# GNN kernel: one-hots of the adjacency matrix in bf16 with the edges innermost, read by TensorE with a step

## The chip, the cores and the metric

The kernel runs on one core of one Trainium2 chip. The metric is the device time of one execution in microseconds (us); the median of repeated runs is compared. "The profiled execution" is one further run that the hardware profiler recorded.

## What is computed

Four graph layers follow one another on N = 6250 nodes with 128 features and E = 106250 edges (`src`, `dst`; edges sorted by `dst`, at random in `src`). Each is `x = x + layer(relu(layernorm(x)))`. Cut to what matters here:

```python
# L0: message passing, attention, feed-forward
msg = (Xn @ msg_w + msg_b)[dst]
agg = segment_sum(msg, src)                 # sum over the edges of each source node
X = X + relu(((1 + eps) * Xn + agg) @ lin_w + lin_b)
e = tanh((Xn @ Wq)[src] + (Xn @ Wk)[dst]); alpha = softmax over the edges of one src
X = X + segment_sum(alpha * ((Xn @ Wy + b)[dst] + e @ We + b), src); X = X + ffn(X)
# L1: segment_sum(edge_attr, src), three dense layers with batch norm
# L2: segment_sum(h[src], dst), products with W_self, W_inter
# L3: segment_sum((nodes @ Wm)[src], dst), a GRU cell, a layer norm
```

The sums of L0 by `src` and of L2 and L3 by `dst` need only how many edges join each pair of nodes. The kernel writes these counts once as a dense matrix A (6272 x 6272, bf16) into DRAM (`atab`) and reads it back three times.

## The kernel before

**Sizes.** The nodes are padded to NB = 49 blocks of 128. GLO = 32 is the number of windows of a destination block (GD = 4 nodes each), HALF = 16 windows make a "half", KEYS = NB * GD = 196 is the width of one product, GRP = NB * GLO = 1568.

**Before the stage.** DVE sorts the edges into blocks by counting (`bucket`, `ranks`), makes fields of each edge, and counts degrees (`degrees`). POOL meanwhile scatters edge data to DRAM (`payload`) by indirect DMAs, ten to a lot (L632), 830 in all; it goes on with this through the two stages below. GpSimd then gathers for each window 128 consecutive edges (`att`/`oh_f`, 32 indirect DMAs), PE turns them (L1730) and ACT writes them from PSUM into two f32 tables, `fw1` (source block and low bits of dst, a number below 196) and `fw2` (place of the source in its block, below 128). Column b * 32 + g of a table holds the edges of one window, one to a partition; ACT's copy writes with a step of 32 elements (helper line L1377, 128x392).

**The adjacency stage** (`adjacency` in the vector, tensor and scalar blocks) has 49 turns b of two halves h. For each half

* DVE makes two one-hots in bf16: `bkey` (L878, 16 windows x 196 keys, compares `iota_ps` with `fw1`) and `blo` (L880, 16 x 128, compares with `fw2`). The iota is f32 in PSUM, `fw1`/`fw2` are f32 in SBUF and stand still along the innermost dimension. The two halves have buffers of their own: h = 0 in `big`, h = 1 in `arena` (`q_f`). DVE waits on `b_ps` until PE is through with the buffer's last use, which is two halves back.
* PE multiplies for each of the 16 windows `blo` (stationary, 128 columns) with `bkey` (moving, 196 columns), L1747, into PSUM at `n % 2 * 1024 + j * 256`: four products are a set, and two sets have room. A set waits on `b_ev`, that is until ACT has emptied the set two back.
* ACT casts a set (4 x 196 = 784 columns) to bf16 into `stage[i]` (`evict`, helper line L1377), 4 sets a half. After 8 sets its queue issues the DMA of 1568 KB to `atab` (L1429). There are two stages; `evict` waits on `s_stage`.

The one-hots of one window lie one after another, so both of PE's operands are contiguous:

```python
bkey = [v_[:, 0:HALF * KEYS].rearrange("p (g k) -> p g k", k=KEYS) for v_ in bhots]
ins = m.matmul(ps[:, at_:at_ + KEYS], blo[h][:, s_ * SETG + j, :],
               bkey[h][:, s_ * SETG + j, :], start=True, stop=True)
```

**After the stage.** `by_src`: DVE splits the features into bf16 parts (L910 to L913), ACT's queue reads A back in 98 transposing DMAs (L1443, `att<-atab`), and PE multiplies (L1795, 1911 products, for each piece a wait for its DMA). Then payload lots are summed (L1842, L1053), then the nodes, attention, and the later layers. Two other users of A read it untransposed (L1761). A helper `over(v, n)` repeats a row n times by a step of 0, `along(v, w)` repeats each element w times innermost. POOL, the SP queue and the two table users keep their program order whatever the stage does; the order of each engine's work is written out by hand, and only semaphores join the engines.

Of the kernel before, what the change touches and what calls it, by code (L numbers as in the profile page):

```python
# [23 lines left out]
BF16 = mybir.dt.bfloat16  # L24
ALU = mybir.AluOpType
# [3 lines left out]
P = 128  # L29
# [38 lines left out]
GRP = NB * GLO  # L68
KEYS = NB * GD
# [5 lines left out]
HALF = GLO // 2  # L75
SETG = 4
# [40 lines left out]
def gnn_kernel(nc, x, src, dst, edge_attr, chunk_numbers, const, weights, rows, out):  # L117
# [4 lines left out]
    with ctx:  # L122
        def sb(name, shape, dt=F32):
            return ctx.enter_context(nc.sbuf_tensor(name, shape, dt))

        def sem(name):
            return ctx.enter_context(nc.semaphore(name))
# [16 lines left out]
        big = sb("big", [P, 2 * NP])  # L144
# [13 lines left out]
        q_f = arena[:, A_Q:A_Q + NB * ATTN]  # L158
# [44 lines left out]
        ps = ctx.enter_context(nc.psum_tensor("ps", [P, 8 * 512], F32))  # L203

        def c_(n, lo=0, hi=None):
            a, w = CONST[n]
            return cst[:, a + lo:a + (w if hi is None else hi)]

        def w_(n, lo=0, hi=None):
            a, w = WEIGHTS[n]  # L210
            return wts[:, a + lo:a + (w if hi is None else hi)]
# [5 lines left out]
        def over(v, n):  # L217

            return v.unsqueeze(1).to_broadcast([P, n, v.shape[1]])

        def along(v, w):

            return v.unsqueeze(2).to_broadcast([P, v.shape[1], w])
# [13 lines left out]
        def at(t, q):  # L237

            lo, hi_ = HALVES[q]
            return bass.ds(t * GB + lo, hi_ - lo)  # L240
# [40 lines left out]
        o = NP  # L281
# [27 lines left out]
        def window(g):  # L309
            return wins[g >= FIRST][:, g - FIRST * (g >= FIRST)]  # L310

        fw1 = big[:, o:o + GRP]
        fw2 = big[:, o + GRP:o + 2 * GRP]
        inside = big[:, o + 2 * GRP:o + 3 * GRP]
        member = q_f[:, 0:GRP]


        bhots = [v_[:, 0:HALF * (KEYS + P) // 2].bitcast(BF16) for v_ in (big[:, o + 2 * GRP:2 * NP], q_f)]
        bkey = [v_[:, 0:HALF * KEYS].rearrange("p (g k) -> p g k", k=KEYS) for v_ in bhots]
        blo = [v_[:, HALF * KEYS:HALF * (KEYS + P)].rearrange("p (g s) -> p g s", s=P) for v_ in bhots]  # L320
        stage = [att[:, i * NP // 2:(i + 1) * NP // 2].bitcast(BF16) for i in range(2)]


# [30 lines left out]
        psC = ps[:, 3072:4096]  # L354
        psT = ps[:, 1024:1024 + BT * 64].bitcast(BF16)
        MCOL = 7 * 512
        iota_ps = ps[:, MCOL:MCOL + 2 * P]
        one_ps = ps[:, MCOL + 2 * P:MCOL + 2 * P + 1]
        hi_ps = ps[:, 2048:2048 + EC]
        csum_ps = [ps[:, i * 512:(i + 1) * 512] for i in range(3)]  # L360

# [21 lines left out]
        S = {n: sem(n) for n in names}  # L383
# [310 lines left out]
        def _(dve):  # L694
            chain = Chain(dve, dve_step)
            v = nc.vector
# [174 lines left out]

            def adjacency():

                with dve.Fori(0, NB) as b:
                    for h in range(2):
                        dve.wait_ge(S["b_ps"], b * (2 * SETS) + (h + 1) * SETS)
                        at_ = b * GLO + h * HALF
                        v.tensor_tensor(bkey[h], over(iota_ps[:, 0:KEYS], HALF),  # L878
                                        along(fw1[:, bass.ds(at_, HALF)], KEYS), ALU.is_equal)
                        v.tensor_tensor(blo[h], over(iota_ps[:, 0:P], HALF),  # L880
                                        along(fw2[:, bass.ds(at_, HALF)], P), ALU.is_equal).then_inc(S["b_hot"], 1)
                dve.wait_ge(S["b_ps"], (2 * NB + 2) * SETS)
                for i in range(2):
                    dve.wait_ge(s_stage[i], 16 + 16 * (NB // 2 + (i < NB % 2)))
# [140 lines left out]
            chain.end(NG)  # L1025
            windows()
            adjacency()
            for t in range(NG):
                split(xn1[:, t * GB:(t + 1) * GB, :], hsp[:, t * GB:(t + 1) * GB, :, :], g3(aggT[:, 0:GW]))\
# [164 lines left out]
            with dve.Fori(0, NG) as t:  # L1194
# [8 lines left out]
                for q in range(2):  # L1203
                    lo, hi_ = HALVES[q]
                    g, hg = at(t, q), hst[:, at(t, q), :]
# [7 lines left out]
                for q in range(2):  # L1213
                    lo, hi_ = HALVES[q]
                    g, hg = at(t, q), hst[:, at(t, q), :]
# [71 lines left out]
            with dve.Fori(0, NG) as t:  # L1287
# [6 lines left out]
                for q in range(2):  # L1294
                    lo, hi_ = HALVES[q]
                    g = at(t, q)
# [348 lines left out]
        def _(pe):  # L1645
            m = nc.tensor
            ident = c_("ident")

            def turnT(src_, dst_, q, n=P):

                for j in range(*HALVES[q]):
                    ins = m.transpose(dst_[0:n, j * P:(j + 1) * P], src_[:, j * n:(j + 1) * n], ident)  # L1652
                return ins
# [9 lines left out]
            def feats(dst_, pairs, q):  # L1663

                lo, hi_ = HALVES[q][0] * P, HALVES[q][1] * P
                for i, (l, r) in enumerate(pairs):
                    ins = m.matmul(dst_[:, lo:hi_], l, r(lo, hi_), start=i == 0, stop=i == len(pairs) - 1)  # L1667
                return ins

            def part(v):  # L1670
                return lambda l, r: v[:, l:r]
# [65 lines left out]
            def adjacency():  # L1737

                with pe.Fori(0, NB) as b:
                    for h in range(2):  # L1740
                        pe.wait_ge(S["b_hot"], b * 2 + (h + 1))
                        for s_ in range(SETS):
                            n = h * SETS + s_
                            pe.wait_ge(S["b_ev"], b * (2 * SETS) + (n + 1))
                            for j in range(SETG):
                                at_ = n % 2 * 1024 + j * 256
                                ins = m.matmul(ps[:, at_:at_ + KEYS], blo[h][:, s_ * SETG + j, :],  # L1747
                                               bkey[h][:, s_ * SETG + j, :], start=True, stop=True)
                            ins.then_inc(S["b_ps"], 1)

            def by_dst(n):
# [72 lines left out]
            m.matmul(psC[:, 64:64 + D], chb[:, :], w_("Wg"), start=True, stop=True).then_inc(S["g_out"], 1)  # L1824
            windows()
            adjacency()
            by_src()

            pe.wait_ge(S["s_free"], WFREE)
            with pe.Fori(0, BATCHES // LOTS) as turn:  # L1830
                for h in range(LOTS):
                    bt = turn * LOTS + h
                    if h % 2 == 0:
                        at_ = None
                        pe.load(pregs, places[:, bass.ds(bt * BT, RING)])
                        at_ = [pe.snap(r, min_val=0, max_val=3 * WSPAN + (HALFB - 1) * WSTEP) for r in pregs]
                    pe.wait_ge(s_oh, bt + 1)
                    pe.wait_ge(s_pay[h], pay_in(h, turn))
                    for k in range(BT):
                        if k % HALFB == 0:  # L1840
                            pe.wait_ge(S["w_clear"], bt * 2 + (k // HALFB + 1))
                        m.matmul(ps[:, bass.ds(at_[h % 2 * BT + k], SW)], lot_hot(h)[:, k, :], lot_pay(h)[:, k, 0:SW],  # L1842
                                 start=False, stop=True, skip_group_check=True).then_inc(S["s_ps"], 1)
# [87 lines left out]
            with pe.Fori(0, NG) as t:  # L1931
# [12 lines left out]
                for q in range(2):  # L1944
                    pe.wait_ge(S["n2_Tc"], t * 6 + (q + 3))
                    for k in range(2):
                        ins = feats(psB[:, 1024 * k:], [(w_("w1", k * P, (k + 1) * P), part(T[1]))], q)
# [14 lines left out]
            for i in (1, 2):  # L1962
# [4 lines left out]
                with pe.Fori(0, NG) as t:  # L1967
# [3 lines left out]
                    for q in range(2):  # L1971
                        ins = feats(psB, [(chb[:, :], f)], q)
                    ins.then_inc(S["l1_mm"], 1)
            with pe.Fori(0, NG) as t:
                pe.wait_ge(S["n3_o"], t + 1)
                pe.wait_ge(S["n3_hs"], t + 1)
                for q in range(2):
                    ins = turnT(temps[0], psA, q)
# [52 lines left out]
            for t in range(NG):  # L2031
# [4 lines left out]
                for q in range(2):  # L2036
                    pe.wait_ge(S["n5_Tc"], t * 2 + q + 1)
                    for k in range(2):
                        ins = feats(psB[:, 1024 * k:], [(w_("ih", k * D, (k + 1) * D), part(T[0])),
                                                        (w_("hh", k * D, (k + 1) * D), part(T[1]))], q)  # L2040
# [111 lines left out]
```

## Time and profile before

| | us |
|---|---|
| median of 3 runs | 4825.6 (4824.74 to 4828.51) |
| the profiled execution, its own time | 4826.27 |
| its span, first to last instruction | 4824.4 |
| adjacency stage, first one-hot to the last DMA issue | 522 to 1068 |
| `by_src`, first to last product (L1795) | 1082.6 to 1530 |

PE is TensorE's matmul, PEld its weight load (it overlaps PE), DVE VectorE, ACT ScalarE, POOL GpSimd, SP the queue of SyncE. In a view of waits or in a timeline, `[2.24 <-DVE big L880]` says that the engine had been idle for 2.24 us and that the instruction of L880 ended the wait. Granted clock 1.0 is 2.4 GHz and 0.5 is 1.2 GHz.

### The profile page before, as it was taken

The numbers are of one execution on the slowest core, as the hardware profiler recorded it, in microseconds if no ns is written. First come the engines' busy times: TensorE is split into PE (matmuls) and PEld (weight loads), VectorE is DVE, ScalarE is ACT, GpSimd is POOL, SyncE is SP. The second block draws the span as 40 slices with busy tenths as digits, with TensorE's granted clock in tenths as the row PEclk, the third lists the DMA queues.
The fourth block names the chain that finished last, engine by engine and source line by source line (L and its number), as shares of the span: only waits on it lengthen the run. The fifth ranks groups of instructions, "written<-read, shape, count | busy, mean of one in ns | idle before, by whom it ended". The sixth has DMA issues, their size and how long they took to land.

```text
span 4824.4 us, 66043 instructions
## 1 busy us (share of the span) xinstructions
PE 3134.7 (65%) x17742; PEld 2173.0 (45%) x17743; DVE 2787.5 (58%) x6105; ACT 1245.5 (26%) x2573; POOL 1783.4 (37%) x1964
## 2 busy tenths in 40 slices
PE   0021455548898775577777777755536998489986
PEld 0011233333344774466666666643314555355543
DVE  8998999991002996566666666655562002620037
ACT  0001455540001442244444444432210001200023
POOL 3777777777400000277777777700000000000000
PEclk9999755559999998678887777766668999699998
DMA  4332577779997771122222222320005663146610
GB/s 116 94 108 83 171 249 248 248 252 240 252 198 174 202 203 46 52 77 76 75 75 75 75 75 74 73 21 11 8 15 170 197 198 98 67 160 200 200 61 19
DMA packets 674621, 607.53 MB, mean 126 GB/s; under 512 B 347482, under 2 KB 611839, under 8 KB 668040
## 3 DMA queue, kind: packets, MB, share of 16 engines
q1 hardware_dynamic: 284804, 303.11, 21.4%
q10 hardware_dynamic: 317828, 158.22, 12.3%
q0 software_dynamic: 71936, 145.53, 11.1%
q8 instruction: 29, 0.48, 0.0%
q14 instruction: 24, 0.20, 0.0%
HBM read 370.25 MB, written 159.44 MB: 110 GB/s over the span
## 4 chain that ended last, share of the span: by engine, by line
PE 42%; DVE 32%; issue 14%; DVEq 4%; DMA 4%; ACT 2%; POOL 1%; ACTq 0%; SPq 0%; POOLq 0%
PE ps L1761 16%; PE ps L1907 7%; PE ps L1795 6%; DMA att<-atab 4%; DVE arena L878 3%; DVE big L878 3%; DVE arena L1115 3%; PE ps L1667 2%; PE ps L1659 2%; PE ps L1842 2%; PE ps L1886 2%; DVE arena L800 2%; PE ps L1652 2%; DVE big L753 1%; DVE bns L789 1%
## 5 line engine op out<-in xcount | busy, mean ns | idle before, releaser
L579 POOL DMA_INDIRECT arena<-ky_table,idx x590 | 577.4, 979 | 918.0 <-issue 880.2
L632 POOL DMA_INDIRECT payload<-arena,sidx x830 | 808.7, 974 | 257.2 <-issue 189.3
L1761 PE MATMUL ps<-arena 128*128 128x385 bf16 (+1 forms) x2450 | 422.9, 328 | 56.3 <-DVE st L1314 32.4
L1795 PE MATMUL ps<-att,arena 128*128 128x512 bf16 (+1 forms) x1911 | 403.6, 373 | 58.9 <-DMA att<-atab 57.6
L1761 PE MATMUL ps<-arena,big 128*128 128x385 bf16 (+1 forms) x2352 | 402.7, 326 | 0.0
L1157 DVE TENSOR_TENSOR big<-big,ps 128x193 f32 x792 | 281.9, 356 | 182.3 <-PE ps L1907 85.4
L1652 PE MATMUL ps<-cst,arena 128*128 128x128 f32 (+1 forms) x588 | 133.5, 389 | 364.5 <-DVE arena L800 118.1
L1377 ACT ACTIVATE att<-ps 128x784 bf16<-128x784 f32 x392 | 301.6, 821 | 249.9 <-PE ps L1747 249.9
L1377 ACT ACTIVATE arena<-ps 128x1280 f32<-128x1280 bf16 (+3 forms) x229 | 180.6, 799 | 718.3 <-PE ps L2010 442.7
L1907 PE MATMUL ps<-arena 128*128 128x193 f32 x1180 | 357.8, 452 | 1.7 <-DVE big L1157 1.6
L1761 PEld LDWEIGHTS ps<-arena 128*128 128x128 bf16 x2450 | 239.7, 98 | 223.6 <-issue 37.2
L579 POOL DMA_INDIRECT big<-ky_table,idx x290 | 279.4, 963 | 94.2 <-issue 79.8
L1795 PEld LDWEIGHTS ps<-att,arena 128*128 128x128 bf16 x1911 | 182.0, 99 | 280.4 <-DMA att<-atab 40.6
L1761 PEld LDWEIGHTS ps<-arena,big 128*128 128x128 bf16 x2352 | 228.9, 97 | 157.7
L1907 PEld LDWEIGHTS ps<-arena 128*128 128x128 f32 x1180 | 270.7, 261 | 27.7 <-issue 21.6
L1842 PE MATMUL ps<-arena 128*128 128x129 f32 x1760 | 231.3, 293 | 73.5 <-ACT ps L1377 54.7
L1516 ACT ACTIVATE arena<-arena,wexp 128x128 f32<-128x128 bf16 x880 | 276.2, 388 | 5.7
L1652 PEld LDWEIGHTS ps<-cst,arena 128*128 128x128 f32 (+1 forms) x588 | 95.5, 193 | 398.4 <-DVE arena L800 127.4
L1886 PEld LDWEIGHTS ps<-arena 128*128 128x128 f32 x1760 | 252.2, 224 | 35.8 <-issue 35.7
L1886 PE MATMUL ps<-arena 128*128 x1760 | 246.2, 304 | 27.2 <-issue 25.6
L923 DVE TENSOR_REDUCE big<-ps 128x384 f32 (+1 forms) x98 | 54.7, 558 | 361.8 <-PE ps L1761 361.8
L1842 PEld LDWEIGHTS ps<-arena 128*128 128x128 f32 x1760 | 219.7, 205 | 85.5 <-issue 84.5
(311 smaller groups left out, 4950.5 us busy)
## 6 DMA issues: line engine op xcount, KB each, us to landing
arena<-atab SPq DMA_DIRECT2D x98, 800.0 KB, 4.3
atab<-att ACTq DMA_DIRECT2D x49, 1568.0 KB, 5.8
big<-atab SPq DMA_DIRECT2D x98, 768.0 KB, 4.3
arena<-payload SPq DMA_DIRECT2D x88, 655.0 KB, 4.5
arena<-in_edge_attr SPq DMA_DIRECT2D x83, 640.0 KB, 4.9
payload<-arena,sidx POOLq DMA_INDIRECT x831
arena<-ky_table,idx POOLq DMA_INDIRECT x590
ky_table<-arena SPq DMA_DIRECT2D x7, 672.0 KB, 3.5
```

The costliest lines, as they stand in the source:

```text
L579: pool.indirect_dma_start(out=to, out_offset=None, in_=table, in_offset=bass.IndirectOffsetOnAxis(ap=idx[:, k:k + 1], axis=0)).then_inc(s_ ...
L632: pool.indirect_dma_start(out=payload, out_offset=bass.IndirectOffsetOnAxis(ap=sidx[:, h * BT + k:h * BT + k + 1], axis=0), in_=ring[:, h ...
L878: v.tensor_tensor(bkey[h], over(iota_ps[:, 0:KEYS], HALF), along(fw1[:, bass.ds(at_, HALF)], KEYS), ALU.is_equal)
L1157: ins = v.tensor_tensor(a, a, p, ALU.add)
L1377: return a.activation(out_, in_, ACT.Copy)
L1516: a.activation(ahot[h][:, k, :], abit[h][:, k, :], ACT.Copy, scale=wexp[:, k:k + 1])\
L1652: ins = m.transpose(dst_[0:n, j * P:(j + 1) * P], src_[:, j * n:(j + 1) * n], ident)
L1761: ins = m.matmul(ps[:, i * 512:i * 512 + w], pieces[i][q][:, h, :], hspw[:, k, 0:w], start=k == 0, stop=k == NB - 1)
L1795: ins = m.matmul(ps[:, lo:hi_], hsp[:, b, s_, :], turned[i % PB][:, lo:hi_], start=b == 0 and s_ == 0, stop=b == NB - 1 and s_ == 2)
L1842: m.matmul(ps[:, bass.ds(at_[h % 2 * BT + k], SW)], lot_hot(h)[:, k, :], lot_pay(h)[:, k, 0:SW], start=False, stop=True, skip_group_check= ...
L1886: ins = m.matmul(ps[:, k * ATTN:(k + 1) * ATTN], onehotT[:, k * P:(k + 1) * P], q, start=True, stop=True)
L1907: m.matmul(ps[:, pair_at(h, k):pair_at(h, k) + AGW], ahot[h][:, k, :], arows[h][:, k, ATTN:ATTN + AGW], start=True, stop=True).then_inc(S[ ...
```

## The change

`fw1` and `fw2` become bf16: they take the first half of the room they had, and ACT's copy and the three instructions of `windows` on `fw2` go by the new type. The one-hots are laid out with the key outside and the 16 windows innermost. The iota comes from a new table `steps` in PSUM banks 4 to 7, bf16, 196 x 16, each number 16 times, made once by two DVE instructions ahead of the loop. All three operands of a comparison are then bf16 and contiguous innermost; `fw1`/`fw2` are repeated by a step of 0 outside. `blo` takes the first 128 of the 196 numbers. PE reads both its operands with a step of 16 elements (32 bytes). `iota_ps` and `one_ps` move by 64 columns to make room. No semaphore changes.

```diff
-        fw1 = big[:, o:o + GRP]
-        fw2 = big[:, o + GRP:o + 2 * GRP]
+        fw1 = big[:, o:o + GRP // 2].bitcast(BF16)
+        fw2 = big[:, o + GRP:o + GRP + GRP // 2].bitcast(BF16)
...
-        bkey = [v_[:, 0:HALF * KEYS].rearrange("p (g k) -> p g k", k=KEYS) for v_ in bhots]
-        blo = [v_[:, HALF * KEYS:HALF * (KEYS + P)].rearrange("p (g s) -> p g s", s=P) for v_ in bhots]
+        bkey = [v_[:, 0:HALF * KEYS].rearrange("p (k g) -> p k g", g=HALF) for v_ in bhots]
+        blo = [v_[:, HALF * KEYS:HALF * (KEYS + P)].rearrange("p (s g) -> p s g", g=HALF) for v_ in bhots]
...
+        steps = ps[:, 2048:2048 + HALF * KEYS // 2].bitcast(BF16).rearrange("p (k g) -> p k g", g=HALF)
...
+                twice = q_f[:, GRP:GRP + KEYS]
+                chain(v.tensor_copy(twice.bitcast(BF16).rearrange("p (k e) -> p k e", e=2), along(c_("iota", 0, KEYS), 2)))
+                chain(v.tensor_copy(ps[:, 2048:2048 + HALF * KEYS // 2].rearrange("p (k g) -> p k g", g=HALF // 2),
+                                    along(twice, HALF // 2)))
...
-                        v.tensor_tensor(bkey[h], over(iota_ps[:, 0:KEYS], HALF),
-                                        along(fw1[:, bass.ds(at_, HALF)], KEYS), ALU.is_equal)
-                        v.tensor_tensor(blo[h], over(iota_ps[:, 0:P], HALF),
-                                        along(fw2[:, bass.ds(at_, HALF)], P), ALU.is_equal).then_inc(S["b_hot"], 1)
+                        v.tensor_tensor(bkey[h], steps, over(fw1[:, bass.ds(at_, HALF)], KEYS), ALU.is_equal)
+                        v.tensor_tensor(blo[h], steps[:, 0:P, :], over(fw2[:, bass.ds(at_, HALF)], P), ALU.is_equal)\
+                            .then_inc(S["b_hot"], 1)
...
-                                ins = m.matmul(ps[:, at_:at_ + KEYS], blo[h][:, s_ * SETG + j, :],
-                                               bkey[h][:, s_ * SETG + j, :], start=True, stop=True)
+                                ins = m.matmul(ps[:, at_:at_ + KEYS], blo[h][:, :, s_ * SETG + j],
+                                               bkey[h][:, :, s_ * SETG + j], start=True, stop=True)
```

VectorE's instructions around the head of the stage's loop, before (L868 is the last of `windows` on the tables, L874 the loop's branch, `big` and `arena` the one-hots of the two halves):

```order
L868 TENSOR_REDUCE st<-arena 128x1
L870 TENSOR_SCALAR wide<-ps 1x1
L874 UNCONDITIONAL_BRANCH
L874 ISA
L878 ISA
L878 TENSOR_TENSOR big<-ps,big 128x3136
L880 ISA
L880 TENSOR_TENSOR big<-ps,big 128x2048
L876 REGISTER_ALU
```

The same place of the changed kernel (its lines stand 2 to 6 lower):

```order
L870 TENSOR_REDUCE st<-arena 128x1
L872 TENSOR_SCALAR wide<-ps 1x1
L877 CAST arena<-cst 128x392
L878 COPY ps<-arena 128x1568
L880 UNCONDITIONAL_BRANCH
L880 ISA
L884 ISA
L884 TENSOR_TENSOR big<-ps,big 128x3136
L885 ISA
L885 TENSOR_TENSOR big<-ps,big 128x2048
L882 REGISTER_ALU
```

Two instructions are new ahead of the loop; inside it the order and the counts of elements are the same. On PE, ACT, POOL and SP no instruction is added, removed or moved.

## Rows read from the trace of the kernel before

**Rows 1.** The page: busy time by engine, and busy tenths in 40 slices of 120.6 us

```profile
PE 3134.7 (65%) x17742; PEld 2173.0 (45%) x17743; DVE 2787.5 (58%) x6105; ACT 1245.5 (26%) x2573; POOL 1783.4 (37%) x1964
PE   0021455548898775577777777755536998489986
DVE  8998999991002996566666666655562002620037
PEclk9999755559999998678887777766668999699998
DMA  4332577779997771122222222320005663146610
```

**Rows 2.** The chain of waits in order of time: start us, us, what

```profile
527.75 3.33 DVE arena L878
...
1058.47 3.40 DVE arena L878
1068.39 5.75 DMA atab<-att
```

**Rows 3.** Timeline of one half of the stage: start us, us, engine line

```profile
770.95 3.40 DVE L878 TENSOR_TENSOR arena<-ps,big 128x3136 bf16<-128x3136 f32 x1
771.17 1.48 PE L1747 MATMUL ps<-big 128*128 128x196 bf16 x8 [2.24 <-DVE big L880]
772.03 1.54 ACT L1377 ACTIVATE att<-ps 128x784 bf16<-128x784 f32 x2 [2.24 <-PE ps L1747]
772.91 1.55 PE L1747 MATMUL ps<-big 128*128 128x196 bf16 x8 [0.26 <-ACT att L1377]
773.79 1.54 ACT L1377 ACTIVATE att<-ps 128x784 bf16<-128x784 f32 x2 [0.21 <-PE ps L1747]
774.29 2.27 DVE L880 TENSOR_TENSOR arena<-ps,big 128x2048 bf16<-128x2048 f32 x1
776.48 3.40 DVE L878 TENSOR_TENSOR big<-ps,big 128x3136 bf16<-128x3136 f32 x1
```

**Rows 4.** Stretches: us, busy (x) of PE PEld DVE ACT POOL, PEclk, DMA, GB/s

```profile
300.00:440.00 140.00, 41.64 (x839) 36.92 (x839) 129.38 (x260) 11.72 (x15) 108.89 (x130) 1.00 0.37 108
527.90:1064.20 536.30, 286.80 (x1552) 179.54 (x1553) 536.17 (x194) 298.50 (x388) 414.52 (x501) 0.55 0.72 246
1082.50:1272.00 189.50, 151.49 (x719) 67.51 (x720) 25.29 (x29) 0.00 (x0) 135.72 (x159) 0.95 1.20 249
1300.00:1530.00 230.00, 228.80 (x1077) 103.84 (x1074) 0.00 (x0) 3.21 (x7) 0.00 (x0) 1.00 0.93 196
```

**Rows 5.** Timeline: the last half of the stage, and its last DMA issue

```profile
1064.20 1.49 PE L1747 MATMUL ps<-arena 128*128 128x196 bf16 x8 [2.17 <-DVE arena L880]
1068.39 0.36 ACTq L1429 DMA_DIRECT2D atab<-att  x1
```

**Rows 6.** Instructions of VectorE by line and shape, elements and mean ns

```profile
L1011 DVE TENSOR_REDUCE arena<-hst 128x128 f32<-128x6272 f32 x1 | 10.6, 10619 | 0.2 <-DVE hst L1009 0.2
L867 DVE SCALAR_TENSOR_TENSOR arena<-big 128x1568 f32<-128x1568 f32 x1 | 1.8, 1792 | 0.0
L866 DVE TENSOR_SCALAR big<-big 128x1568 f32<-128x1568 f32 x1 | 1.0, 977 | 9.5 <-ACT big L1377 9.5
L841 DVE TENSOR_TENSOR arena<-ps,big 128x1225 bf16<-128x1225 f32 x1 | 1.4, 1426 | 0.0
```

**Rows 7.** Instructions of ScalarE by shape: the copy with a step, then others

```profile
L1377 ACT ACTIVATE big<-ps 128x392 f32<-128x392 f32 x8 | 6.2, 868 | 12.3 <-PE ps L1730 12.3
L1377 ACT ACTIVATE arena<-ps 128x512 f32<-128x512 f32 x20 | 11.9, 597 | 6.4 <-PE ps L1652 6.3
L1377 ACT ACTIVATE arena<-ps 128x384 f32<-128x384 f32 x20 | 9.8, 489 | 0.7
...
L1377 ACT ACTIVATE att<-ps 128x784 bf16<-128x784 f32 x392 | 301.6, 821 | 249.9 <-PE ps L1747 249.9
```

**Rows 8.** POOL's scatters (L632) in 545 to 1050 us, then 1068 to 1290

```profile
L632 POOL DMA_INDIRECT payload<-arena,sidx x394: 954/958/984, 545.3 to 1049.8; - x197
...
L632 POOL DMA_INDIRECT payload<-arena,sidx x143: 954/958/1757, 1067.9 to 1271.6; - x143
```

**Rows 9.** All products of `by_src` (L1795), and what PE waited for

```profile
L1795 PE MATMUL ps<-att,arena x1911: 219/379/635, 1082.6 to 1529.6; 128*128 128x512 bf16 x177, 128*128 128x128 bf16 x15
  DMA att<-atab: 98.2, 51
```

More of the change, by code:

```diff
@@ L356, in gnn_kernel @@
         MCOL = 7 * 512
-        iota_ps = ps[:, MCOL:MCOL + 2 * P]
-        one_ps = ps[:, MCOL + 2 * P:MCOL + 2 * P + 1]
+        iota_ps = ps[:, MCOL + 64:MCOL + 64 + 2 * P]
+        one_ps = ps[:, MCOL + 64 + 2 * P:MCOL + 65 + 2 * P]
+        steps = ps[:, 2048:2048 + HALF * KEYS // 2].bitcast(BF16).rearrange("p (k g) -> p k g", g=HALF)
+        assert 2048 + HALF * KEYS // 2 <= MCOL + 64
         hi_ps = ps[:, 2048:2048 + EC]
```

## The prediction

> **What bounds the kernel now.** I read the page's busy shares first, then the chain of waits, then a timeline of the stage, then tables by stretch for what comes after it. No engine is busy for more than 65% of the span, so a mean decides nothing; but in slices 5 to 9 DVE stands at 9 tenths while PE stands at 4 to 5 and its granted clock at 5 tenths [rows 1]. The chain of waits shows the same: from 527.75 to 1058.47 us it is L878, a piece every 5.53 us, 97 times [rows 2]. The timeline of a half says why [rows 3]: L878 starts at 770.95, L880 3.34 us later, the next L878 2.19 us after that, so a half costs 5.53 us of DVE without a gap. PE waits 2.24 us of it for L880, does two sets in 1.48 us, waits for ACT, and does two more in 1.55 us. In the whole stretch DVE is busy for 536.17 of 536.30 us, ACT for 298.50, PE for 286.80 at a granted clock of 0.55, hence mostly at the lower of its levels, 1.2 GHz [rows 4]. So DVE sets the stage, and what comes next is worth knowing to 0.1 us, since everything is multiplied by 98.
>
> Behind the stage lies `by_src`. While POOL's scatters last it runs at a DMA share of 1.20, and PE does 719 products in 189.5 us, 3.79 a us; after them 1077 in 230 us, 4.68 a us [rows 4]. PE waits 98.2 us there for the transposing DMAs [rows 9], nearly all in the first stretch, where it is busy for 151 of 189.5 us against 229 of 230 [rows 4]. Scatters go at 394 in 504.5 us (0.78 a us) beside the adjacency stage and at 143 in 203.7 us (0.70) beside `by_src`, and end at 1271.6 [rows 8].
>
> **The change, part by part.**
>
> *Table.* Two chained DVE instructions ahead of the loop, 392 and 1568 elements. L867 takes 1.79 us for 1568 elements [rows 6]; 392 by its slope are 0.5. Together 2.3 us, all on the path, since DVE is the chain here. Once.
>
> *Windows and tables in bf16.* ACT's eight copies keep count and step, the three DVE operations keep count. I cost them at nothing. They are on the path (the 12.3 us of idle before ACT's copies are PE's turns [rows 7]); at worst the eight, 6.2 us, change by a microsecond.
>
> *DVE's comparisons.* 3136 and 2048 elements take 3.34 and 2.19 us from start to start [rows 3], 1.07 ns each. A mixed comparison of 1225 elements takes 1.43 us [rows 6], the same rate. No row has a two-source instruction whose operands are all 16-bit, so its price is bounded: no gain (5.53 us a half) at one end, two elements at a time at the other, 1.63 + 0.07 and 1.07 + 0.06 = 2.83 us. DVE does have a pace of two at a time, in a form with one source: L866 does 1568 elements in 0.98 us, L867, with two, in 1.79 [rows 6]. I take 2.83, by L866, because each element now is half as wide on all three sides; whatever lies below 5.30 is hidden by PE in the forecast. The Trainium skill speaks against it in one place: VectorE: DVE Perf Modes, section "The perf-mode tier table", gives `tensor_tensor` with any PSUM operand no faster rate than one element a cycle, while "Why PSUM operands drop a tier" of the same page allows the packed mode for 16-bit. By the first the half would stay at 5.53 us; no row here shows which holds.
>
> *PE's reads with a step of 32 bytes.* This decides. Contiguous, 8 products take 1.55 us with the last one's drain, and 16 are done well inside 3.3 us [rows 3]. At 1.2 GHz 196 columns are 163 ns. No row shows PE reading with such a step. Two rows show other engines doing it: DVE's sum over `hst` (L1011) reads 6272 f32 with a step of 512 bytes in 10.62 us, 1.69 ns each, where a contiguous operation takes 1.14 (1792 ns for 1568) [rows 6]. ACT's table copy writes 392 elements with a step of 128 bytes in 868 ns; contiguous ones go from 489 to 597 ns for 128 more elements, 0.84 ns each, so 392 would take 496, and the step costs 372 ns: 1.79 ns an element [rows 7]. Two engines with different rates of their own meet at about 1.7 ns as soon as each element is a piece of memory of its own. I read this as a limit of the memory's side, which PE meets too. The bounds for one product are then 163 ns (no penalty) and 196 x 1.79 = 351 ns; I take the reading row: 196 x 1.69 = 331 ns, 16 x 331 = 5.30 us a half, at either level of PE's clock, since the 163 ns of the lower one are already less. The weights (128 reads of 1.69 ns, 216 ns) go beside the products of the window before, as PEld overlaps PE now. The Trainium skill, SBUF — State Buffer, section "Specifications (TRN2)", says that SBUF is read in 16-byte lines, that at least two hits to a line are needed for full rate, and that each crossing to a new line has a price. It names no engine as exempt; the two rows above agree (1.69 and 1.79 ns), and by this rule the change takes a wait from DVE and gives it to PE.
>
> *Stage.* PE begins at 522.1 + 2.3 + 2.83 = 527.2 (now 527.9). The end of the stage is that plus 97 halves plus the last half up to the DMA issue. It checks on the kernel before: 527.9 + 97 x 5.53 + 4.2 = 1068.4 [rows 5]. With 5.30: 527.2 + 514.1 + (5.30 + 1.1 for the last eviction) = 1047.7, which is s = 20.7 us earlier. ACT with 4 evictions of 0.82 us a half and DVE with 2.83 are covered by PE's 5.30.
>
> *What `by_src` gives back.* If the stage ends s earlier, 143 + 0.78 s scatters are still to come, and they go on at 0.70 a us: they end at 1272.1 + 0.11 s, practically where they end now. PE begins at 1082.5 - s, does 3.79 products a us until then, and 4.68 a us from there on: of 1911 in all the end moves by 0.79 s. A fifth of every saving is lost to the scatters. Nothing behind it depends on s otherwise.
>
> *Sum.* 0.79 x 20.7 = 16.3 us. The profiled execution took 4826.3 us: 4826.3 - 16.3 = 4810.0. It stood 0.7 above the median: **4809 us**, 0.3% faster. (A measurement of this kernel tells 0.2%, 9.7 us, from no change.)
>
> **Rivals.**
>
> *A. PE reads with a step for free.* For it: the ACT row is a write and the DVE row a sum, and neither is an operand of PE. Against it: two engines of three show the penalty. Then the bound is PE and ACT taking turns over the two PSUM sets: two sets in 1.76 us (ACT's pairs start at 772.03 and 773.79 [rows 3]), 3.52 a half. Stage end 527.2 + 97 x 3.52 + 4.2 = 872.8, s = 195.6, gain 0.79 x 195.6 = 154, **4672 us**. DMA carries it: 0.37 for what goes on without the stage, 0.35 x 5.53 / 3.52 = 0.55 for the writes, 0.92 in all, and 1.20 is seen [rows 4]. If PE's clock rises with its share, ACT alone is the bound, 4 x 0.72 = 2.88 a half (two in 1.54 us [rows 3], one in 0.82 [rows 7]), s = 258: 4622. This is the case's lower end.
>
> *B. Slower: one reader for both operands.* The weights then do not hide: (128 + 196) x 1.69 = 548 ns a product, 8.76 us a half, stage end 527.2 + 849.7 + 9.8 = 1386.7, s = -318. The scatters are over by then, so `by_src` takes 1911 / 4.68 = 408 us from 1400.8 on and ends at 1809 instead of 1530: **5105 us**. For it: PEld and PE read the same partitions in the same moment; DVE writes there too. Against it: today's weight loads overlap. It need not go all the way: the change loses from 5.53 / 16 = 346 ns a product on, measurably from 354 on (5.66 us a half); 407 ns (2.08 a column, the two reads in each other's way by a fifth) give a half of 6.5 us and 4900.
>
> *C. DVE stays at one element a cycle.* Half 5.53 us, plus the table: **4828 us**, if PE takes up to 346 ns. This is also the case in which the change does not do what it says. The tier table named above says just this; for it stands only that no row shows the faster rate.
>
> **How the numbers follow.** Forecast (331 ns, with 1.60 to 1.79 ns a column around it: 4790 to 4834): 0.40. A or something between it and the forecast: 0.32. B from 1.8 ns a column up to the full price: 0.22. C: 0.06. Of the forecast's case 0.24 lies below 337 ns a product and is faster by over 0.2%, 0.13 within, 0.03 beyond. Faster 0.24 + 0.32 = 0.56; same 0.13 + 0.06 = 0.19; slower 0.03 + 0.22 = 0.25. The range takes in A but for its lower end and B up to 407 ns: 4635 to 4900, leaving out about 0.04 below and 0.13 above. The forecast's own range is 4790 to 4834.
>
> **What the profile will show.** DVE's comparisons at 1.77 and 1.20 us (right) or 3.40 and 2.27 (C). PE's products starting 331 ns apart, with PE busy throughout the stage and DVE idle for half of it, waiting for L1752. If products start 163 ns or less apart and ACT waits for PE or PE for ACT in turns, it is A; if weight loads stand between products, B. Stage's last DMA issue at 1048; scatters' end near 1274; last product of `by_src` near 1514. Wrong altogether would be a `by_src` that doesn't keep four fifths of what the stage gains, or scatters that slow down.

## The result, and the profile after

The changed kernel takes 4864.35 us in the median of 5 runs (4854.0 to 4865.43), the kernel before 4828.51 on the same chip (4824.74 to 4835.66): ratio 1.0067, 95% interval 1.0053 to 1.0082. It is slower by 0.5 to 0.8%. The forecast was 4809, faster by 0.3%; its range, 4635 to 4900, held the time, its own narrower one, 4790 to 4834, did not.

The page after, the rows that answer to [rows 1]:

```profile
PE 3418.5 (70%) x17703; PEld 2232.8 (46%) x17743; DVE 2534.0 (52%) x6107; ACT 1275.5 (26%) x2573; POOL 1785.2 (37%) x1964
PE   0021699997898876577777777755536998389985
DVE  8998555552001996566666666655563002620037
PEclk9999999999999998677777777766667999689998
DMA  4332577779998772122222222230004663146610
```

In slices 6 to 9 the roles are exchanged: PE at 9 tenths and a granted clock of 9 tenths or more, DVE at 5. The timeline of a half, against [rows 3] (the changed kernel, VectorE, then PE):

```profile
771.58 1.79 DVE L884 TENSOR_TENSOR big<-ps,big 128x3136 bf16<-128x3136 bf16 x1 [2.96 <-PE ps L1752]
773.29 1.21 DVE L885 TENSOR_TENSOR big<-ps,big 128x2048 bf16<-128x2048 bf16 x1
777.35 1.79 DVE L884 TENSOR_TENSOR arena<-ps,big 128x3136 bf16<-128x3136 bf16 x1 [2.84 <-PE ps L1752]
```

```profile
782.80 5.98 PE L1752 MATMUL ps<-arena 128*128 128x196 bf16 x16
788.59 6.10 PE L1752 MATMUL ps<-big 128*128 128x196 bf16 x16
```

DVE makes its one-hots in 1.79 and 1.21 us instead of 3.40 and 2.27, and then waits 2.9 us for PE. PE does 16 products without a gap; they begin 5.79 us apart, so a product costs 362 ns, where it was about 169 ((1.55 - 0.37) / 7, eight products with a last one of 0.37 us). The stage from one DMA issue to the last, and the start of `by_src`:

```profile
L1434 ACTq DMA_DIRECT2D atab<-att x49: 343/343/404, 545.9 to 1103.2; - x49
```

```profile
L1800 PE MATMUL ps<-att,arena x1872: 219/379/634, 1117.4 to 1559.1; 128*128 128x512 bf16 x172, 128*128 128x128 bf16 x16
```

That is (1103.2 - 545.9) / 96 = 5.805 us a half in the mean, against 5.53. (1872 of the 1911 products of `by_src` have a record here; all 1911 weight loads do, and the last of them starts at 1558.9.) ACT's eight copies into the tables, against the first of [rows 7]:

```profile
L1382 ACT ACTIVATE big<-ps 128x392 bf16<-128x392 f32 x8 | 13.9, 2165 | 11.2 <-PE ps L1735 11.2
```

A copy with the same count and half the bytes takes 2165 ns instead of 868. The records of neighbouring copies overlap; from one start to the next it is 1.74 us (13.9 / 8), where before two copies of a pair started 0.66 us apart.

### The profile page after: what moved, and what is told of

It is laid out like the page before. It is cut to its first block, busy times and chain, and to the rows that moved or that the text cites. A ratio compares the mean times of both kernels' runs of the same rounds, so it can differ in the third digit from the quotient of the medians.

```text
span 4862.5 us, 66006 instructions
## 1 busy us (share of the span) xinstructions
PE 3418.5 (70%) x17703; PEld 2232.8 (46%) x17743; DVE 2534.0 (52%) x6107; ACT 1275.5 (26%) x2573; POOL 1785.2 (37%) x1964
## 4 chain that ended last, share of the span: by engine, by line
PE 54%; DVE 24%; issue 10%; DVEq 4%; DMA 4%; ACT 3%; POOL 0%; ACTq 0%; SPq 0%; POOLq 0%
PE ps L1766 16%; PE ps L1752 12%; PE ps L1912 7%; PE ps L1800 6%; DVE arena L1120 3%; DMA att<-atab 3%; PE ps L1672 2%; PE ps L1664 2%; PE ps L1847 2%; PE ps L1891 2%; DVE arena L802 2%; PE ps L1657 2%; DVE big L755 1%; DVE bns L791 1%; DVE sc L1136 1%
## 5 line engine op out<-in xcount | busy, mean ns | idle before, releaser
L1382 ACT ACTIVATE att<-ps 128x784 bf16<-128x784 f32 x392 | 324.0, 827 | 256.7 <-PE ps L1752 256.7
L1752 PE MATMUL ps<-big 128*128 128x196 bf16 x784 | 294.3, 544 | 5.7 <-DVE big L885 5.7
L1752 PE MATMUL ps<-arena 128*128 128x196 bf16 x784 | 292.6, 544 | 0.0
L1912 PEld LDWEIGHTS ps<-arena 128*128 128x128 f32 x1180 | 275.5, 265 | 28.1 <-issue 22.2
L1891 PEld LDWEIGHTS ps<-arena 128*128 128x128 f32 x1760 | 256.3, 227 | 29.1 <-issue 29.1
```

The source lines that it names most:

```text
L1382: return a.activation(out_, in_, ACT.Copy)
L1752: ins = m.matmul(ps[:, at_:at_ + KEYS], blo[h][:, :, s_ * SETG + j], bkey[h][:, :, s_ * SETG + j], start=True, stop=True)
L1891: ins = m.matmul(ps[:, k * ATTN:(k + 1) * ATTN], onehotT[:, k * P:(k + 1) * P], q, start=True, stop=True)
L1912: m.matmul(ps[:, pair_at(h, k):pair_at(h, k) + AGW], ahot[h][:, k, :], arows[h][:, k, ATTN:ATTN + AGW], start=True, stop=True).then_inc(S[ ...
```

## The experiments

Here are the means of a half, from the first to the last of the 49 issues of L1429's DMA divided by 96, and where the stage and `by_src` end. These columns are read from the profiled execution, the time is the median; the profiled execution of e8 took 4683.99 us, 20 less than its median, that of e3 4726.47, that of e9 4696.39. Where PE sets the half, a product is a half divided by 16, else it is read from a timeline:

| kernel | PE's step | half, us | a product, ns | last DMA issue | last product of `by_src` | time, us |
|---|---|---|---|---|---|---|
| before | none | 5.53 (DVE) | 169 | 1068.4 | 1529.6 | 4828.51 |
| after | 32 B | 5.805 | 363 | 1103.2 | 1559.1 | 4864.35 |
| e4 | 32 B, tables in runs | 5.80 | 363 | 1095.8 | 1555.8 | 4856.31 |
| e6 | 32 B, DVE idle | 5.81 | 363 | 1107.9 | 1561.8 | 4862.12 (one run) |
| e1 | 32 B, moving alone | 5.68 | 355 | 1092.4 | 1550.0 | 4854.91 (one run) |
| e2 | 32 B, weights alone | 4.46 (DVE) | 166 to 176 | 972.8 | 1464.0 | 4768.84 (one run) |
| e5 | 16 B | 5.66 | 354 | 1088.9 | 1543.6 | 4850.94 (one run) |
| e3 | 8 B | 3.91 | 176 | 916.6 | 1422.3 | 4733.5 |
| e7 | 8 B, tables in runs | 3.93 | 177 | 909.9 | 1421.2 | 4726.66 |
| e8 | 8 B, tables in runs, three sets | 3.45 | 178 | 862.3 | 1376.3 | 4703.96 |
| e9 | 4 B, tables in runs, three sets | 3.46 | 90 | 864.4 | 1390.3 | 4697.04 |

**e1: the step on the moving operand alone**

```diff
-        blo = [...].rearrange("p (s g) -> p s g", g=HALF) for v_ in bhots]
+        blo = [...].rearrange("p (g s) -> p g s", s=P) for v_ in bhots]
-    v.tensor_tensor(blo[h], steps[:, 0:P, :], over(fw2[...], P), ALU.is_equal)
+    v.tensor_tensor(blo[h], over(iota_ps[:, 0:P], HALF), along(fw2[...], P), ALU.is_equal)
-    ins = m.matmul(..., blo[h][:, :, s_ * SETG + j], ...)
+    ins = m.matmul(..., blo[h][:, s_ * SETG + j, :], ...)
```

> Only the moving operand (196 keys) keeps the step of 32 bytes; the weights are contiguous again, made by the old f32 comparison (2.2 us), so DVE needs about 3.9 us a half and stays hidden. Theory M (the moving read alone sets the pace, 363 ns a product as in the changed kernel): products still start 360 to 363 ns apart, half 5.8 us, total within 5 us of the changed kernel. Theory S (the stepped weight load of 150 ns does not overlap the stepped moving read, 150 + 213 = 363): products start about 213 ns apart if the load hides again, at most 98 + 213 = 311 ns; half 3.9 to 5.0 us, stage shorter by 80 to 185 us.

Measured: 4854.91 us, 5.68 us a half, 355 ns a product, weight loads of 0.13 us instead of 0.15. The stepped weights are worth 8 ns a product; the moving read alone makes 355 of the 363. Theory M stands, S falls. The total is 9 us below that of the changed kernel, where 5 was the most expected: M had left no room for the 8 ns.

**e2: the step on the weights alone** (`bkey` by the old comparison, laid out as before)

> Only the weights (128 columns) keep the step; the moving operand is contiguous, made by the old f32 comparison (3.3 us), so DVE needs about 4.5 us a half. M: weight loads of 150 ns hide beside the products, 16 products take 2.6 us at most, DVE sets the half at 4.5 us, PE waits for it; total about 100 us less in the stage than the kernel before, 4745 or so. S: a product costs 150 + 82 (at 2.4 GHz) to 163 = 232 to 313 ns, 3.7 to 5.0 us a half with the waits for ACT on top: 4.5 to 5.5 us, PE rather than DVE without gaps.

Measured: 4768.84 us. The timeline of e2's PE:

```profile
781.13 1.53 PE L1753 MATMUL ps<-arena 128*128 128x196 bf16 x8 [1.49 <-DVE arena L886]
782.92 1.60 PE L1753 MATMUL ps<-arena 128*128 128x196 bf16 x8 [0.26 <-ACT att L1383]
```

PE again waits for DVE (1.49 us here, 113.1 / 97 = 1.17 in the mean of the stage), and eight products take 1.60 us, where they took 1.55 before the change. The half is DVE's 4.46 us. Stepped weights hide, as the forecast had it, but for 5 to 8 ns a product; of rival B nothing more is left. Half of the change alone, without the step on the moving side, is already 1.2% faster in this run. The time is 24 us above the 4745 expected: the stage is shorter by 96 us, near the 100 forecast, but only 66 of them are left at the end of `by_src`.

**e3: groups of four windows, a step of 8 bytes**

```diff
+        GI = 4
-        bkey = [...].rearrange("p (k g) -> p k g", g=HALF) for v_ in bhots]
+        bkey = [...].rearrange("p (q k g) -> p q k g", k=KEYS, g=GI) for v_ in bhots]
+        steps = ps[:, 2048:2048 + GI * KEYS // 2]...      # each number GI times
+    v.tensor_tensor(bkey[h], steps_of(KEYS), repeated(fw1, at_, KEYS), ALU.is_equal)
+    ins = m.matmul(..., blo[h][:, w // GI, :, w % GI], bkey[h][:, w // GI, :, w % GI], ...)
```

`steps_of` and `repeated` repeat the small table over the 16 / GI groups, and each group's GI windows over the keys, by steps of 0.

> The layout in groups of 4 windows: PE's step is 4 elements (8 bytes), DVE's operands stay 16-bit and contiguous. If PE's cost is one of 16-byte lines (each read a line of its own at a step of 32 bytes, two reads to a line at 8 bytes), the cost is gone: products back at 163 ns or less, DVE 3.0 us a half, PE and ACT in turns 3.5 us a half or 2.9, total 4625 to 4690. If the cost comes from any step at all (packed weight reads lost, an element at a time), products stay at 363 ns and the total at 4860. DVE may fall back to one element a cycle on runs of 4; then the half is 5.5 us and the total about 4835.

Measured: 4733.5 us (4726.47 to 4735.77), ratio 0.9806 (0.9789 to 0.9822). Half of the price of a product is gone, down to near the 169 ns of the kernel before, and DVE keeps its pace with runs of 4 (1.79 and 1.21 us). e3's PE, eight products in 1.59 us, so (1.59 - 0.355) / 7 = 176 ns each:

```profile
700.13 1.59 PE L1761 MATMUL ps<-arena 128*128 128x196 bf16 x8 [0.20 <-ACT att L1390]
701.92 1.59 PE L1761 MATMUL ps<-arena 128*128 128x196 bf16 x8 [0.20 <-ACT att L1390]
703.71 1.59 PE L1761 MATMUL ps<-big 128*128 128x196 bf16 x8 [0.20 <-ACT att L1390]
706.46 1.59 PE L1761 MATMUL ps<-big 128*128 128x196 bf16 x8 [1.16 <-ACT att L1390]
```

Two sets each 1.79 us is the turn-taking of PE and ACT that rival A had at 1.76. The longer wait in the fourth row comes once in two halves, about the time of ACT's DMA issue. It is 0.85 us in the mean of the stage instead of 0.20, so the mean half is (4 x 1.79 + 0.65) / 2 = 3.91 and not 3.6 us. Of ACT's waits only 8.6 us in the stage end with a DMA. The time is 44 us above the upper end of what was expected; where they are is told below.

**e4: the tables written in runs**

```diff
-    ins = copy(f.rearrange("p (h g) -> p g h", g=GLO)[:, r * RG:(r + 1) * RG, :],
-               ps[:, bank:bank + RG * NB].rearrange("p (g h) -> p g h", h=NB))
+    ins = copy(f.rearrange("p (h g) -> p h g", g=GLO)[:, :, r * RG:(r + 1) * RG],
+               ps[:, bank:bank + RG * NB].rearrange("p (g h) -> p h g", h=NB))
```

> The changed kernel with one difference: ACT writes the two bf16 tables with windows innermost (runs of 8 elements instead of single elements with a step of 64 bytes; PSUM is read with the step instead). If the 2165 ns of a copy are the price of single 2-byte writes, a copy falls to about 500 ns, PE starts some 7 to 9 us earlier and 0.79 of it stays: 4857 instead of 4864. If the cost is elsewhere (the type, PSUM), nothing changes. Products stay at 363 ns in both.

Measured: 4856.31 us (4852.54 to 4857.58), ratio 1.0056 (1.0039 to 1.0073). The copies of e4:

```profile
L1382 ACT ACTIVATE big<-ps 128x392 bf16<-128x392 f32 x8 | 3.5, 494 | 14.3 <-PE ps L1735 14.3
```

494 ns, which is the contiguous price (496 by [rows 7]), though PSUM is now read with a step. PE's first product comes at 525.8 instead of 533.1 us. So the copies' price is that of single bf16 writes 64 bytes apart: 4.4 ns each from start to start (13.9 us / 8 / 392), or 0.84 + (2165 - 496) / 392 = 5.1 by the working that gave 1.79 for the f32 tables. Runs of 8 cost nothing extra, and neither does a stepped PSUM read. The interval of the ratio overlaps with that of the changed kernel, so the gain in the total is not shown, only that in the stage.

**e5: groups of eight windows, a step of 16 bytes**, as e3 with `GI = 8`

> Groups of 8 windows: PE's step is 8 elements, 16 bytes. Theory L (1.85 ns for each 16-byte line that a moving read opens): at 16 bytes every element still opens a line of its own, so products start 360 ns apart as at 32 bytes, half 5.8 us, total 4855 to 4865. Theory F (the cost grows with the distance): a value between the 163 to 180 ns of an 8-byte step and 363 ns, and a total between 4735 and 4860 by it.

Measured: 4850.94 us, 5.66 us a half, 354 ns a product. All of the cost is there at 16 bytes, at 32 there is hardly more. It doesn't grow with the distance from there on: F falls. The total is 4 us below the lower end given for L, as a product is 354 ns and not 360.

**e6: DVE out of the stage**

```diff
+                for h in range(2):
+                    chain(v.tensor_tensor(bkey[h], steps, over(fw1[:, 0:HALF], KEYS), ALU.is_equal))
+                    chain(v.tensor_tensor(blo[h], steps[:, 0:P, :], over(fw2[:, 0:HALF], P), ALU.is_equal))
                 with dve.Fori(0, NB) as b:
...
-                        v.tensor_tensor(bkey[h], steps, over(fw1[:, bass.ds(at_, HALF)], KEYS), ALU.is_equal)
+                        v.tensor_tensor(bkey[h][:, 0:1, :], steps[:, 0:1, :], over(fw1[...], 1), ALU.is_equal)
```

> The changed kernel with DVE nearly out of the stage: the one-hots of the first half are made once, in the loop DVE writes 16 elements of each; the counts in the adjacency matrix are therefore wrong, and their work for PE, ACT and the DMAs is the same. If part of the 363 ns comes from DVE reading and writing the same memory while PE reads (theory C), products come closer together, toward the 331 ns (1.69 ns a column) of the forecast: half 5.3 us, stage 45 us shorter. If the limit is PE's own (theory L), 360 to 363 ns stay and the stage is the same to 5 us.

This kernel leaves out the one-hots of every half but the first, so the counts that it writes are not those of the input.

Measured: 4862.12 us in its one run. DVE is idle, PE is not faster:

```profile
L887 DVE TENSOR_TENSOR big<-ps,big 128x16 bf16<-128x16 bf16 x48 | 8.0, 166 | 266.9 <-PE ps L1755 266.9
```

```profile
781.71 5.96 PE L1755 MATMUL ps<-big 128*128 128x196 bf16 x16
787.49 5.98 PE L1755 MATMUL ps<-arena 128*128 128x196 bf16 x16
```

A half is 5.81 us in the mean, the same as with DVE at work. VectorE's accesses have no part in the 363 ns. What ScalarE, GpSimd and the DMAs write and read in the same memory meanwhile was not taken away in any run.

**e7: e3 and e4 together**

> Groups of 4 windows and the table written in runs of 8 by ACT, both as tried apart. If they add up, PE starts near 526 instead of 533 us and 0.7 of the 7 us stays: 4728, against 4733.5 for the groups alone.

Measured: 4726.66 us (4718.0 to 4730.45), ratio 0.9781 (0.9764 to 0.9797); PE starts at 524.7 instead of 533.2, as expected. The total agrees with 4728; against e3 the intervals of the two ratios overlap.

**e8: e7 with three sets in PSUM**

```diff
-    pe.wait_ge(S["b_ev"], b * (2 * SETS) + (n + 1))
+    pe.wait_ge(S["b_ev"], b * (2 * SETS) + (n if n > 1 else n + 1))
-    at_ = n % 2 * 1024 + j * 256
+    at_ = n % 3 * 1024 + j * 256          # ACT's bank likewise; steps moves to column 3072
```

A turn has 8 sets and starts again at the first of the three places, so its first two sets still wait as with two places.

> The same with room for three sets in PSUM instead of two (the number table takes only 392 columns now and moves behind them). If PE and ACT taking turns over two sets is what sets the half at 3.6 us, ACT runs without gaps, 2.9 to 3.1 us a half, the stage is 50 to 65 us shorter, and with 0.7 of it kept the total is 4683 to 4693. If the DMA engines are the limit by now (share 0.88 in the stage with groups of 4), ACT waits for its stage buffers instead, and the total stays above 4705.

Measured: 4703.96 us (4683.99 to 4709.92), ratio 0.9741 (0.9725 to 0.9758): better than e7 (the intervals 0.9725 to 0.9758 and 0.9764 to 0.9797 do not meet), and between the two expectations. Timeline of ACT in one turn b (two halves):

```profile
704.70 5.84 ACT L1390 ACTIVATE att<-ps 128x784 bf16<-128x784 f32 x8 [1.02 <-PE ps L1761]
```

Eight evictions without a gap in 5.84 us, and 1.02 us of idle around ACT's own DMA issue: 6.86 us for two halves, 3.43 a half, the mean of 3.45. The idle time is ended by PE, whose first set of a turn had itself waited for ACT (0.56 us before 703.02), two sets back; that a third place at the turn would close the gap was not tried. ACT comes nearest to setting the stage now; of its idle time only 16.1 us in the whole stage end with a DMA, though the DMA engines stand at 0.97. Its PE, 16 products in 3.02 us, (3.02 - 0.355) / 15 = 178 ns each, at a mean granted clock of 0.71 in the stage (the second fence, 540 to 820 us, columns as in [rows 4]):

```profile
706.30 3.02 PE L1761 MATMUL ps<-arena 128*128 128x196 bf16 x16
```

```profile
540.00:820.00 280.00, 244.13 (x1300) 131.87 (x1298) 233.28 (x162) 236.90 (x326) 204.13 (x246) 0.71 0.97 331
```

**e9: e8 with groups of two windows, a step of 4 bytes**

> Groups of 2 windows with three sets: PE's step is 4 bytes, four reads to a 16-byte line, DVE's innermost runs are 2 elements. With groups of 4 products start 178 to 179 ns apart, where the kernel before has 169. Theory L (1.85 ns a line): at 8 bytes two reads share a line, 0.92 ns a column or 181 ns; at 4 bytes 0.46 ns, below what the lower clock needs, so the pace is 169 again. If the 10 ns come from something else (both operands non-contiguous at all), 178 stay. The total changes by under 10 us, since ACT and DVE bound the half, as long as DVE's packed pace survives runs of 2 (1.79 and 1.21 us); if it does not, the half is 5.5 us and the total near 4835.

Measured: 4697.04 us (4686.72 to 4700.86), ratio 0.9718 (0.9702 to 0.9734), not told apart from e8. DVE keeps 1.79 and 1.21 us with runs of 2. PE of e9:

```profile
700.83 0.53 PE L1761 MATMUL ps<-arena 128*128 128x196 bf16 x4 [0.19 <-ACT att L1390]
701.54 0.53 PE L1761 MATMUL ps<-arena 128*128 128x196 bf16 x4 [0.19 <-ACT att L1390]
```

Four products in 0.53 us, the last one with 0.26: 90 ns each, about half of the 169 expected. I had reckoned with the lower clock; the granted clock is 0.82 over the stage, and 90 ns is what 196 columns and little more cost at 2.4 GHz (82 ns). Contiguous operands come no lower. The kernel before has one pair of sets inside a stretch with a granted clock of 1.00:

```profile
544.47 0.85 PE L1747 MATMUL ps<-arena 128*128 128x196 bf16 x8 [2.23 <-DVE arena L880]
```

That is (0.85 - 0.25) / 7 = 86 ns each, and over all its products of the stage that start where the granted clock is at its upper level the median is 88, in e9 it is 89. At 8 bytes the products of e8 start 177 ns apart in the median where the granted clock is at its upper level, and 177 where it is at its lower. So the 8-byte step is not free either: it costs about what the lower clock costs, and gains nothing from the upper one. That the stage of e9 is as long as that of e8, at half the price of a product, shows that PE doesn't set it.

## Why the prediction was wrong

*The bound before, and DVE's price: right.* DVE set the stage at 5.53 us a half. The packed pace came: 1.71 us from one start to the next (771.58 to 773.29) against 1.70, and 1.21 us for the other. Rival C, and with it the tier table of VectorE: DVE Perf Modes in the Trainium skill, does not hold here: a comparison of 16-bit operands with one in PSUM took 0.55 ns an element (1.71 us / 3136), where the f32 form took 1.07. The other section of that page, "Why PSUM operands drop a tier", is the one that the rows bear out.

*The mechanism, PE bound by stepped reads of 16-byte pieces: right, and this is the step whose size was off.* The forecast took 1.69 ns a column from DVE's reading row, 331 ns a product; measured were 362 to 363 ns, 1.85 a column. The point from which the change loses was given as 346 ns, and 354 for a measurable loss. A tenth in the price of one read turned the sign: with 331 ns the stage would have ended 49.2 us earlier than it did, which leaves a gain of 0.79 x (49.2 - 34.8) = 11 us in spite of the tables. The other row at hand, ACT's write with 1.79 ns, would have given 351 ns and 4834 us; it was nearer, but by the starts of two copies 0.66 us apart it is 1.68 ns too, so no row at hand gave the 1.85. e1 puts the limit on the moving operand, e2 clears the weights but for some 8 ns, e6 clears VectorE. That the wide range held the time is luck: it reached beyond 4834 for rival B, in which the two operands' reads get in each other's way, and that was 8 ns of the 363.

*Its form.* A product takes 354 to 363 ns at 16 and 32 bytes, 176 to 178 at 8, 90 at 4. The steps from 8 bytes on fit one number, 1.80 to 1.85 ns for each 16-byte piece of the moving operand: 196 pieces at 16 and 32 bytes (354 / 196 = 1.81, 363 / 196 = 1.85), 98 pieces at 8 bytes (176 / 98 = 1.80, 178 / 98 = 1.82). For the 49 pieces at 4 bytes that number would be 88 to 91 ns, which can't be told from the 86 to 89 ns of contiguous operands at the upper clock level: the 90 ns agree with it and don't prove it. The Trainium skill says in SBUF — State Buffer, section "Specifications (TRN2)", that lines have 16 bytes and that at least two hits to a line are needed for full rate. The lines agree (16 bytes cost as much as 32, 8 bytes half of it). Two hits are needed here but not enough: they give 178 ns where four give 90.

*The tables, costed at nothing: wrong.* ACT's eight copies grew from 868 to 2165 ns, together from 6.2 to 13.9 us, where a microsecond was put as the worst. VectorE's first operation behind them (L866, now L868) began at 522.53 us instead of 516.91, 5.6 us later, in a run whose part up to L863 was 1.1 us ahead. Half as many bytes were not cheaper to write one by one. e4 shows it: in runs of 8 the copies take 494 ns and PE starts at 525.8 us.

*The stage in sum.* Forecast 20.7 us earlier, measured 1103.2 - 1068.4 = 34.8 later, a miss of 55.5: 97 x (5.807 - 5.30) = 49.2 from the price of a product (5.807 from PE's starts at 533.10 and 1096.38), 5.9 from the start (533.1 against 527.2), 0.4 from the last half.

*What `by_src` gives back.* For s = -34.8 the law gives -27.5; its last product came 29.5 us later, and the scatters ended at 1268.5. With savings the law was too kind: e3 has s = 151.8 and keeps 107.3 us, 0.71 instead of 0.79, and e8 s = 206.1 and 153.3, 0.74; e2, e7 and e9 keep 0.69, 0.68 and 0.68. (The 98.2 us of [rows 9] that the prediction gave as PE's wait are two waits added, 57.6 us of the products and 40.6 of the weight loads beside them; of the 57.6 about a third lies outside the first stretch. The law was worked out from rates and doesn't use them.) e3's stretch beside the scatters:

```profile
931.00:1297.00 366.00, 298.62 (x1353) 129.87 (x1353) 26.02 (x30) 3.21 (x7) 263.31 (x314) 0.93 1.21 250
```

PE does 1353 products in 366 us, 3.70 a us instead of 3.79, at a DMA share of 1.21, and the scatters end at 1296.8 instead of 1289. Both are small steps in the same direction. Why the share kept is lower was not tried apart.

*Rival A* had the right bound (turns of two sets in 1.79 us) once the step is 8 bytes, but left out what stands around ACT's DMA issue, 0.65 us in two halves, and the late start: 3.91 us instead of 3.52, and with the smaller share kept, 4733 instead of 4672.

*Left open.* Of the 38.1 us between the two profiled executions, 29.5 are there at the end of `by_src`. The other 8.6 lie behind it, where no instruction was changed; the kernel before spreads over 11 us from run to run (4824.74 to 4835.66), which would hold them, but every variant profiled here shows a tail of 3298 to 3306 us (from the last product of `by_src` to the last instruction) where the kernel before has 3294.8 in its one profile, so an effect of the changed code behind the stage isn't excluded.

## What to carry to other kernels

Before one engine's layout is turned for its sake, put a price on the other engine's reads by the piece of memory and not by the element: here 1.80 to 1.85 ns for each 16-byte piece that PE's moving operand opens, as long as that is more than its columns take by the clock, and on the stationary one no more than some 8 ns a product. Between the two layouts there was a third, groups as small as the packed pace of VectorE allows (2 to 4 elements), which kept nearly all of both sides and turned +0.7% into -1.9% (e3), and with the tables in runs and a third set into -2.6 to -2.8% (e8, e9). And when the change of a loop's bound is a matter of a tenth, the row that is taken for its price decides the sign: give each row at hand its own case, and room beyond them when none is of the engine in question.

## What the runs showed that I had not expected

ACT writes single bf16 elements 64 bytes apart at 5.1 ns each, nearly three times the 1.79 ns of single f32 elements 128 bytes apart (by starts alone 4.4 against 1.7); runs of 8 bf16 go at the contiguous price (494 ns). PE's rate for an 8-byte step, 176 to 178 ns for 196 columns, is the same with a mean granted clock of 0.57 (e3) and 0.71 (e8): the clock's upper level buys nothing there, and at a 4-byte step it halves the price (90 ns). With its one-hots out of the way, the stage of e8 went by ScalarE, 5.84 us of evictions and 1.02 us around its own DMA issue, although PE was busy for longer (244.13 of 280 us against 236.90) and DVE (233.28) hardly less. e9 clears PE (189.53 of 280 us, and the stage as long); the DMAs, at a share of 0.97, are cleared only by how few of ScalarE's waits end with them.
